# Query logits as three products of single-pass halves, with the drain, x_pre, the last matrices and the first loads in another order

### What does this kernel compute?

```python
def xattn(q, k, v, Wq, Wk, Wv, Wo, bo, g):          # q = layernorm(x), k = v = context, each (16, 256, 2048)
    qh = einsum('bcn,oc->bon', q, Wq)               # query logits: 8 heads of 64
    kh = einsum('bcn,oc->bon', k, Wk)               # key logits
    qh = softmax(qh, over a head's 64) * SCALE
    kh = softmax(kh, over n)
    context = einsum('bhdn,bhen->bhde', kh, vh)
    out = Wo @ (context^T qh) + bo
    return out / norm(out) * g * 16
x = x + xattn(layernorm(x), ctx, ctx, ...)
x = x + ffn(layernorm(x))   # maps = x_norm @ (W_res, W_pre, W_post); 50 Sinkhorn iterations on a 4x4 matrix a row;
                            # x_pre = sum of 4 streams by H_pre; y = x_pre @ W_branch; out = H_res @ streams + y * H_post
```

### What was edited?

Query logits are made by three fp32r products too: centred x is split into a high and a low part in the tiles that hold the context's parts in the key phase, ScalarE makes the high part and GpSimd the low one, and Wq is split once. The next sample's context parts wait for the query products that read these tiles, and move to later steps. The statistics, centring, y and Sinkhorn tasks move to other places: the Sinkhorn steps leave round 0 and query steps 0 to 4. The sum of a pair's exponents uses x_pre's space. In the query drain, return_pair goes ahead of attention_out, and the next sample's first key logits ahead of both. At the start the first context goes to x_sb[1], its low parts are made by VectorE, and its loads wait for nothing. In the tail the last group's matrices are made by VectorE, between the pairs of own rows.

```diff
         for i in range(NQ):
-            put(keys[(9, 11, 14, 15)[i]], "stat", b, i)
-        put(keys[16], "mean", b)
-        for ct in range(CT):
-            for i in range(NQ):
-                put(keys[(18, 19, 21, 23, 24, 25, 26, 27)[ct * NQ + i]], "center", b, ct, i)
-        put(keys[17], "shift", b)
+            put(keys[8 + i], "stat", b, i)
+        put(keys[14], "mean", b)
+        for i in range(NQ):
+            for ct in range(CT):
+                put(keys[16 + CT * i + ct], "center", b, ct, i)
+        late = keys[25:] + [("Q", b, i) for i in range(STEPS)]
+        for i in range(NQ):
+            put(late[i if i < 3 else 7], "x half", b, i, 0)
+            for ct in range(CT):
+                put(late[1 + CT * i + ct], "x half", b, i, 1 + ct)
+        if b == 0:
+            put(keys[20], "wq", b)
+        put(keys[15], "shift", b)
         if b:
             put(keys[13], "load x_t", b)
         if b + 1 < NB:
-            put(keys[25], "load", b + 1)
+            put(keys[29], "load", b + 1)
             for i in range(NQ):
-                put(keys[28 + i] if i < 2 else ("Q", b, 3 * i - 3), "ctx", b + 1, i, -1)
+                put(keys[28 + i] if i < 2 else ("Q", b, 4 * i - 1), "ctx", b + 1, i, -1)
                 for ph in range(1 + CT):
-                    put(("Q", b, 3 * i + ph), "ctx", b + 1, i, ph)
+                    put(("Q", b, 4 * i + 4 + ph), "ctx", b + 1, i, ph)
         if b:
-            put(keys[7], "pre", b - 1, 0)
-            put(keys[8], "pre", b - 1, 1)
-            put(keys[9], "pre", b - 1, 2)
+            put(keys[12], "pre", b - 1, 0)
+            put(keys[13], "pre", b - 1, 1)
+            put(keys[14], "pre", b - 1, 2)
             for ct in range(CT):
                 for ph in range(6):
-                    put(keys[((10, 12, 13, 14, 15, 16), (18, 20, 21, 22, 23, 24))[ct][ph]], "y", b - 1, ct, ph)
+                    put(keys[((15, 16, 20, 21, 22, 23), (22, 24, 28, 29, 30, 31))[ct][ph]], "y", b - 1, ct, ph)
     put(TAIL, "norm", NB - 1)
     put(TAIL, "logits", NB - 1)
...
-        free = [place for place in order_of_places[starts[gr]:starts[gr + 1] - 8] if place[0] != "A"]
-        free = free[:SINK * 8 // 7]
+        free = [place for place in order_of_places[starts[gr]:starts[gr + 1] - 8]
+                if place[0] == "B" and place[2] or place[0] == "Q" and place[2] >= 5]
+        free = free[:SINK]
         for n in range(SINK):
             put(free[n * len(free) // SINK], "sink", gr)
...
+        put(TAIL, "own first", n)
+    last_made = 0
+    for n, upto in enumerate((0, 4, 7, len(MIX_TILES[LAST]))):
         put(TAIL, "own", n)
-    for n in range(len(MIX_TILES[LAST])):
-        put_mix(TAIL)
-        if n % 3 == 2:
-            put(TAIL, "own store", n // 3)
-    for n in range(len(MIX_TILES[LAST]) // 3, CT * STREAMS // 2):
+        for k in range(last_made, upto):
+            put(TAIL, "last matrix", known - len(MIX_TILES[LAST]) + k)
         put(TAIL, "own store", n)
+        for _ in range(last_made, upto):
+            put(TAIL, "mix", mixed)
+            mixed += 1
+            put_loads(TAIL)
+        last_made = upto
...
+        in_h, in_l = (sb(f"in_{h}", [P, CT, N], F32R) for h in "hl")
         stage = [sb(f"stage{i}", [P, CT, BANK]) for i in range(2)]
...
-        chain_t = sb("chain_t", [P, C])
+        on = sb("on", [P, 2, C])
+        chain_raw, chain_t = on[:, 0, :], on[:, 1, :]
         chain_m = sb("chain_m", [P, P])
         merged = sb("merged", [P, DT, C])
         q_sb = [sb(f"q_sb{i}", [P, 2, HID]) for i in range(QB)]
-        on = sb("on", [P, 2, C])
         x_pre = sb("x_pre", [P, COLS])
         pre_t = sb("pre_t", [P, COLS])
...
-        qhalf = sb("qhalf", [P, 2 * HEADS, DIM_HEAD // 2])
+        qhalf = x_pre[:].rearrange("p (h d) -> p h d", d=DIM_HEAD // 2)
...
+        def staged(b, i):
+            return stage[i % 2][:] if b else x_sb[1][:, :, i * BANK:(i + 1) * BANK]
...
                 (wv[:], wv_t.rearrange("(t p) o -> p t o", p=P)),
                 (wo[:], wo_t.rearrange("(t p) o -> p t o", p=P)),
...
             def load_ctx(b, i):
-                n = b * NQ + i
+                n = (b - 1) * NQ + i
                 if n >= 2:
                     w.wait_ge(s_cl, (n - 1) * CT)
-                elif n:
+                elif n == 1:
                     w.wait_ge(s_wkl, 1)
-                nc.sync.dma_start(stage[i % 2][:],
+                nc.sync.dma_start(staged(b, i),
                                   ctx[b].rearrange("(t p) n -> p t n", p=P)[:, :, quarter(i)]).then_inc(s_ctx[i], 16)
...
                 if b:
                     w.wait_ge(s_x[i], b * 16)
+                if b == 1:
+                    w.wait_ge(s_cl0, NQ)
...
                     w.wait_ge(s_wkl, 1)
-                    w.wait_ge(s_cl, (b * NQ + i + 1) * CT)
+                    if b:
+                        w.wait_ge(s_cl, ((b - 1) * NQ + i + 1) * CT)
+                    else:
+                        w.wait_ge(s_cl0, i + 1)
                     if b and i < 2:
                         w.wait_ge(s_qsub, (b - 1) * NT + NT - 1 + i)
                     elif b:
                         w.wait_ge(s_scl, ((b - 1) * PAIRS + PAIRS - 3 + i) * 2)
                 cols = slice(dt * P, (dt + 1) * P)
                 for ct in range(CT):
-                    nc.tensor.matmul(big[i], wk_h[:, ct, cols], ctx_h[:, ct, quarter(i)], start=ct == 0, stop=False)
-                    nc.tensor.matmul(big[i], wk_h[:, ct, cols], ctx_l[:, ct, quarter(i)], start=False, stop=False)
-                    t = nc.tensor.matmul(big[i], wk_l[:, ct, cols], ctx_h[:, ct, quarter(i)], start=False, stop=ct == CT - 1)
+                    nc.tensor.matmul(big[i], wk_h[:, ct, cols], in_h[:, ct, quarter(i)], start=ct == 0, stop=False)
+                    nc.tensor.matmul(big[i], wk_h[:, ct, cols], in_l[:, ct, quarter(i)], start=False, stop=False)
+                    t = nc.tensor.matmul(big[i], wk_l[:, ct, cols], in_h[:, ct, quarter(i)], start=False, stop=ct == CT - 1)
                 t.then_inc(s_kl, 1)
...
                     w.wait_ge(s_kexp, kl_count(b, DT - 1, i))
-                w.wait_ge(s_cent, (b + 1) * CT * NQ)
-                w.wait_ge(s_small[8], 16)
+                w.wait_ge(s_wql, 1)
+                w.wait_ge(s_xl, (b * NQ + i // PER + 1) * CT)
+                at = slice(i * P, (i + 1) * P)
                 for ct in range(CT):
-                    t = nc.tensor.matmul(big[i % 2], x_sb[b % 2][:, ct, i * P:(i + 1) * P], wq[:, ct, :], start=ct == 0,
-                                         stop=ct == CT - 1)
+                    nc.tensor.matmul(big[i % 2], in_h[:, ct, at], wq_h[:, ct, :], start=ct == 0, stop=False)
+                    nc.tensor.matmul(big[i % 2], in_h[:, ct, at], wq_l[:, ct, :], start=False, stop=False)
+                    t = nc.tensor.matmul(big[i % 2], in_l[:, ct, at], wq_h[:, ct, :], start=False, stop=ct == CT - 1)
                 t.then_inc(s_ql, 1)
             def query_transpose(b, i):
...
-                        w.wait_ge(s_blk, n + 1)
+                        if n < last_group:
+                            w.wait_ge(s_blk, n + 1)
+                        else:
+                            w.wait_ge(s_lastblk, n - last_group + 1)
...
                         key_context(b, DT - 1, 2 * i + 1)
+                    if b + 1 < NB and i in (17, 19, 21, 23):
+                        key_logits(b + 1, 0, (17, 19, 21, 23).index(i))
+                    if i >= NT and i % 2 == 0 and i < NT + 10:
+                        return_pair(b, (i - 10) // 2)
                     if 5 <= i < NT + 5:
                         attention_out(b, i - 5)
-                    if i >= 10 and i % 2 == 0 and i < NT + 10:
+                    if 10 <= i < NT and i % 2 == 0:
                         return_pair(b, (i - 10) // 2)
-                    if b + 1 < NB and i in (16, 17, 21, 23):
-                        key_logits(b + 1, 0, (16, 17, 21, 23).index(i))
                     if 4 <= i < NT + 4:
...
             w = Passed(e)
+            w.wait_ge(s_wkh, 1)
+            nc.vector.tensor_tensor(wk_l[:], stage[1][:], f32(wk_h[:]), ALU.subtract).then_inc(s_wkl, 1)
+            for i in range(NQ):
+                w.wait_ge(s_ch, i + 1)
+                nc.vector.tensor_tensor(in_l[:, :, quarter(i)], staged(0, i), f32(in_h[:, :, quarter(i)]),
+                                        ALU.subtract).then_inc(s_cl0, 1)
             w.wait_ge(s_small[0], 16)
...
+            def last_matrix(n):
+                k = n % LOADS
+                w.wait_ge(s_mixld[k], (n // LOADS + 1) * 48)
+                w.wait_ge(s_const, CONSTS)
+                nc.vector.tensor_tensor(mix_w[k][0:ONES, :, :], mix_mask[0:ONES, :].unsqueeze(2).broadcast_to([ONES, TOK, STREAMS]),
+                                        mix_co[k][0:ONES, :].unsqueeze(1).broadcast_to([ONES, TOK, STREAMS]),
+                                        ALU.mult).then_inc(s_lastblk, 1)
```

(73 more changed lines are left out.)

### What does the profiler show before the change?

The page is one execution under the profiler, slowest core; times in us unless marked ns, Lnnn a source line. Parts: engine busy times, 40 slices in busy tenths (PEclk is TensorE's granted clock), DMA queues, the critical chain, the costliest instruction groups (busy, mean ns, idle before and its releaser), DMA issues.

```text
span 2836.7 us, 34124 instructions
## 1 busy us (share of the span) xinstructions
PE 2528.3 (89%) x11492; PEld 1838.4 (65%) x11492; DVE 1715.8 (60%) x4226; ACT 1103.8 (39%) x2374; POOL 921.2 (32%) x870
## 2 busy tenths in 40 slices
PE   6989899999989899998989989898998989989853
PEld 5777777777666677666667666666766667666510
DVE  2444534446766757455674867634687685876685
ACT  2434334434333333434334343343433334343322
POOL 2433415060513315061340605224062250521412
PEclk9999999999999999999999999999999999999976
DMA  6112121212112121423323222232323414231254
GB/s 214 45 64 93 60 90 45 94 40 97 52 56 93 60 82 38 136 78 108 123 75 120 84 91 69 84 125 68 126 78 106 124 49 139 77 107 36 80 164 136
DMA packets 200140, 255.65 MB, mean 90 GB/s; under 512 B 43550, under 2 KB 109854, under 8 KB 199966
## 3 DMA queue, kind: packets, MB, share of 16 engines
q1 hardware_dynamic: 199966, 253.47, 28.4%
HBM read 177.53 MB, written 75.89 MB: 89 GB/s over the span
## 4 chain that ended last, share of the span: by engine, by line
PE 72%; DVE 17%; ACT 3%; issue 3%; POOL 2%; DMA 1%; SPq 0%; DVEq 0%; POOLq 0%; ACTq 0%
PE big L666 15%; PE kc_bank L609 15%; PE big L641 13%; PE tb L651 4%; PE tb L708 4%; PE tb L595 3%; PE big L583 3%; PE big L585 3%; PE big L584 3%; PE tb L719 3%; PE misc L688 3%; DVE stats L838 2%; ACT turned L1199 2%; PE kc_bank L685 1%; DVE ska L1015 1%
## 5 line engine op out<-in xcount | busy, mean ns | idle before, releaser
L1199 ACT COPY turned<-tb 128x512 f32<-128x512 f32 x512 | 297.6, 586 | 937.0 <-PE tb L651 660.0
L666 PE MATMUL big<-merged,turned 128*128 128x256 f32 x2048 | 492.9, 383 | 62.4 <-ACT turned L1199 61.0
L609 PE MATMUL kc_bank<-ctxt,turned 128*128 128x256 f32 x2048 | 492.2, 385 | 32.5 <-ACT turned L1199 32.5
L666 PEld LDWEIGHTS big<-merged,turned 128*128 128x128 f32 x2048 | 380.9, 190 | 207.8 <-issue 124.8
L641 PE MATMUL big<-wq,x_sb 128*128 128x512 f32 x1024 | 486.5, 600 | 5.9 <-DVE q_sb L908 5.1
L609 PEld LDWEIGHTS kc_bank<-ctxt,turned 128*128 128x128 f32 x2048 | 379.0, 194 | 89.4 <-issue 46.4
L1414 POOL TENSOR_TENSOR ctx_l<-stage,ctx_h 128x512 fp32r<-128x512 f32 x128 | 164.1, 1283 | 602.5 <-ACT ctx_h L1234 602.5
L1444 POOL TENSOR_TENSOR q_sb<-q_sb,qsum 128x1024 f32<-128x1024 f32 x128 | 243.4, 1901 | 272.8 <-DVE qsum L920 272.8
L811 DVE TENSOR_REDUCE kmax<-big 128x1 f32<-128x512 f32 x256 | 174.6, 686 | 225.9 <-PE big L585 224.9
L719 PE MATMUL tb<-mix_ld,mix_w 121*96 121x512 f32 (+2 forms) x324 | 192.0, 692 | 105.1 <-POOL mix_w L1426 85.6
L641 PEld LDWEIGHTS big<-wq,x_sb 128*128 128x128 f32 x1024 | 181.5, 192 | 157.4 <-issue 146.8
(11 more groups left out here) (137 smaller groups left out, 3692.8 us busy)
## 6 DMA issues: line engine op xcount, KB each, us to landing
mix_ld<-streams SPq DMA_DIRECT2D x157, 240.0 KB
stage<-in_ctx SPq DMA_DIRECT2D x64, 512.0 KB, 5.8
ctxt<-in_ctx_t SPq DMA_DIRECT2D x64, 512.0 KB, 6.4
x_sb<-in_x SPq DMA_DIRECT2D x64, 512.0 KB, 6.3
x_tr<-in_x_t SPq DMA_DIRECT2D x64, 512.0 KB, 6.7
streams<-x_sb SPq DMA_DIRECT2D x64, 512.0 KB, 2.8
out<-mix_out SPq DMA_DIRECT2D x157, 192.0 KB, 2.2
streams<-y_sb SPq DMA_DIRECT2D x32, 256.0 KB, 2.0
```

Of the source, the lines that this page charges most:

```text
L609: t = nc.tensor.matmul(kc_bank[:, 0:C], turned[n % 3][:, j * P:(j + 1) * P], ctxt[:, nt, :], start=nt == 0, stop=nt == NT - 1)
L666: t = nc.tensor.matmul(big[2 + p % 2][:, half], turned[n % 3][:, dt * P:(dt + 1) * P], merged[:, dt, :], start=dt == 0, stop=dt == DT - 1)
L1199: nc.scalar.copy(turned[k % 3][:], tb[n % 2][:]).then_inc(s_tba, 1)
```

### How fast was the old version?

| | |
|---|---|
| time, median of 3 runs | 2837.36 us (2836.42 to 2837.56) |
| the profiled execution: its own time | 2838.41 us |
| the profiled execution: its span | 2836.7 us, mean granted clock 0.961 |
| TensorE matmuls busy | 2528.3 us (89%) |
| VectorE busy | 1715.8 us (60%) |
| ScalarE busy | 1103.8 us (39%) |
| GpSimd busy | 921.2 us (32%) |
| chain that ended last | TensorE 72%, VectorE 17%, ScalarE 3%, issue 3%, GpSimd 2%, DMA 1% |
| query logits, matmuls busy | 486.5 us in 1024 instructions |
| key logits, matmuls busy | 250.6, 208.4 and 208.0 us in 3 x 512 instructions |

### What did the forecast say?

The prediction took TensorE to bound the kernel in the query steps. From 2837 us it took 65 (product), 12 (start), 12 (tail) and 2 (drain), giving 2746, plus 3 for splitting: 2749 us, with 2716 to 2785 holding it 8 times in 10.

### Did it help?

New time over old: 0.9592, so faster.

| | before | after |
|---|---|---|
| time, median | 2836.89 us (2834.55 to 2837.56, 4 runs) | 2719.66 us (2718.61 to 2723.15, 4 runs) |
| ratio after to before | | 0.9592, 95% interval 0.958 to 0.9604 |
| span of the profiled execution, mean granted clock | 2836.7 us, 0.961 | 2717.5 us, 0.958 |

A forecast was written before the change was run, and what follows sets the result against it.

The forecast's parts named there:

- The product saves 0.34 us a tile: Query steps: six split products take 1.38 us instead of 1.72, so each of 256 query tiles costs 0.34 us less, 87 us in all.
- A quarter of it is lost to VectorE and 65 us remain: Query steps: VectorE has hardly any slack in a 3.54 us step, so of the product's 87 us some 65 remain.
- The Sinkhorn steps only as a cost: Query steps that keep Sinkhorn steps: these stand closer together on VectorE, counted within the quarter of the gain taken away.
- GpSimd can take the low halves: GpSimd, busy 28.63 of 40 us in query steps, gets the low halves of x, most of them in the last key round.
- The 3 us put back for the splitting work: Last key round: making the halves of x costs 3 us, added back to the forecast sum.
- The start gains 12 us: Kernel start: first key logits, at 33.39 us behind loads whose waits now go, come about 12 us earlier.
- The tail gains 12 us: Tail: last group's matrices, made between the pairs, let most mixing run earlier than after the 31.55 us wait; about 12 us.
- The drain's order gives 2 us: Query drain: its new order gives perhaps 2 us in all.
- The way to the slower side: Query steps: VectorE's denser Sinkhorn steps stretch each of 256 to 4.4 us, giving 2939 us; chance of slower 0.03.

### Why the prediction held in its total and missed in its largest term

**The main cause.** The largest single part of the 117 us, 48 us, comes from where the Sinkhorn steps no longer stand; the split product is the second, with 30. With the Sinkhorn places of before put back alone, the changed kernel took 2767.55 us, 48 more than its 2719.66. With the query product put back alone to f32, it took 2749.73 us, 30 more. The first key logits start 12.1 us earlier, and from the first of the last sample's own rows to the end the kernel takes 37.7 us and not 50.7, 13 less (read from the two traces, not run by themselves). With the drain's old order it took 2725.65 us, 6 more, which is hardly clear of the noise. These are 109 of 117; they interact, and each was measured with all the others in place, so that the sum is no proof that nothing else counts. The new places of the statistics, centring, y and the context's parts were not tried by themselves.

**The product saves 0.34 us a tile: nearly right.** A steady query step went from 3.88 to 3.56 us, 0.32 less. The six products take 1.49 us and not the forecast 1.38, a saving of 0.23; the other 0.09 comes from the transposes ahead of them, where 0.35 us now pass until the next product and 0.44 passed before.

**A quarter of it is lost to VectorE and 65 us remain: this step failed.** 30 us remained. With the product put back alone to f32, TensorE was busy for 2523.1 us and idle for 225.5; in the changed kernel it is busy for 2462.5 and idle for 255.0. So 61 us of its work went and not 87, and half of those came back as waiting. The loss to VectorE that was forecast did come: TensorE waits 17.0 us for VectorE to empty a query bank, against 2.1 with the f32 product, 11.6 of them in samples 12 to 15, where a group's 116 Sinkhorn steps share the places of two samples and not of four. Elsewhere query steps ran at TensorE's pace beside them (the query stretch of sample 5 took 55.58 us, that of sample 2, which has none, 55.59), and all query stretches together were 52 us shorter than with the f32 product.

What the prediction left out is the drain, the stretch from a sample's last query product to the next sample's second round of keys. In the samples with Sinkhorn steps the work of the other engines isn't done when TensorE has finished its products; it is waited for in the drain. All drains together were 21 us longer than with the f32 product: TensorE idled for 114.7 us in them against 103.5, and was busy for 497.5 us against 487.2 with the same work at a lower granted clock (0.89 against 0.95 in sample 8). Over the whole kernel its waits for the returned rows of x went from 32.9 to 46.0 us. That the Sinkhorn steps make the difference is read from the pair of samples 2 and 5, which kept 4.1 and 2.8 us of the product's gain, query stretch and drain together (in sample 8, where finished samples are mixed too, the query stretch was 3.9 us shorter and the drain 4.0 longer); no run took those steps away.

**The Sinkhorn steps only as a cost: the step that was missing.** The prediction counted their denser places against the change. It didn't ask what the places were worth that they left. In two stretches TensorE waits for VectorE's next result, though VectorE is far from full. In key round 0 a Sinkhorn step stands ahead of round 1's maxima: giving these places back took the key rounds from 958 to 1003 us and the kernel to 2742.47 us. In query steps 0 to 4 it stands between the links of the chain that merges the context: giving those back took the query stretches from 924 to 969 us and the kernel to 2776.39 us, of which 27 us come from two drains where mixing collided with it. Put from query step 5 on, the same steps cost the query stretch of sample 5 nothing. They aren't free there: with all Sinkhorn places of before, key rounds and query stretches took 75 us more, but the drains 24 less, and the tail 3 less. Of the 48 us, 36 are TensorE's idle time (291.0 us against 255.0) and 12 the same matmuls taking longer, at a mean granted clock of 0.948 against 0.958.

**GpSimd can take the low halves: right, as far as tested.** With no halves made and an f32 product the kernel took 2752.56 us, and 2749.73 with the halves made. The 3 us put back for the splitting work are not seen. No run shows what the halves cost beside the shorter product.

**The start gains 12 us: right.** 33.39 us became 21.26.

**The tail gains 12 us: right by the traces, and not to be seen in the tail's length.** From the first own row on it is 13.0 us shorter; VectorE makes the matrices between pairs, GpSimd has no work left there, and the wait of 31.55 us for a matrix is one of 17.34. But TensorE ended its products of x's last returned rows 44.9 us after the last query product and not 32.1, and the way from the last query product to the end stayed at 191.8 us, from 192.6. With the f32 product, with the old Sinkhorn places and with the old drain order that way was 188.0, 188.6 and 186.6 us, so the lost time is in part already counted in what these three are worth. In the 44.9 us TensorE was idle for 11.4 us and busy for 33.5 at a granted clock of 0.82, in the 32.1 before idle for 5.4 and busy for 26.7 at 0.99. VectorE waits there 6.3 us for a logarithm that stands behind a copy on ScalarE, which waits for transposes; these stand behind TensorE's wait for x's rows, and behind eight products that took 3.76 us where they take 1.89 at full clock. The timeline after, in that drain:

```profile
2537.73 1.08 PE L716 MATMUL kc_bank<-ident,x_tr 128*128 128x128 f32 x4 [5.00 <-POOL x_tr L1523]
...
2540.17 3.76 PE L697 MATMUL big<-merged,turned 128*128 128x256 f32 x8
2543.72 1.02 PE L682 MATMUL tb<-ident,q_sb 128*128 128x128 f32 x4
2544.78 0.59 ACT L1252 COPY turned<-tb 128x512 f32<-128x512 f32 x1 [5.33 <-PE tb L682]
2545.26 0.22 ACT L1336 ACTIVATE skr<-skb 128x16 f32<-128x16 f32 x1
...
2545.58 0.18 DVE L1068 TENSOR_TENSOR skv<-skv,skr 128x16 f32<-128x16 f32 x1 [6.29 <-ACT skr L1336]
```

**The drain's order gives 2 us: too small.** It gives 3.8 us in each of samples 0 to 3, but loses 3.3 in each of samples 8 and 9, and gives 6 in all.

**The way to the slower side**, query steps of 4.4 us through denser Sinkhorn steps, did not come: the query stretch of sample 5 took 55.58 us, as that of sample 2, and the slowest, that of sample 13, took 64.4 us for 15 steps, 4.3 each, where it took 71.1 before. The two errors, 35 us too much for the product and 48 us not counted for the places, largely cancelled, which was luck. The time came 29 us under the forecast of 2749, and 4 us above the low end of its range.

### What carries over to other kernels?

An engine's share of a long window says whether it keeps up on average; whether a side task may stand in a place is read from what the engine must deliver next, and to whom. So ask of a task that moves not only what it costs where it goes, but what waited behind it where it was. When TensorE gets faster in one stretch of a software pipeline, look for the gain in the drain behind it before booking it.

### What did the runs show of the hardware?

A short VectorE instruction that writes 128x2 elements takes far longer beside GpSimd's long ones. Timeline after: a maximum with a constant, on 128x2 elements, while GpSimd multiplies, and another one alone.

```profile
2534.41 1.90 POOL L1506 TENSOR_TENSOR q_sb<-q_sb,qsum 128x1024 f32<-128x1024 f32 x1 [5.10 <-DVE qsum L962]
2534.80 1.54 DVE L970 TENSOR_SCALAR nrm<-nrm 128x2 f32<-128x2 f32 x1
...
2560.13 0.17 DVE L970 TENSOR_SCALAR nrm<-nrm 128x2 f32<-128x2 f32 x1 [5.16 <-ACT squares L1268]
```

It ends with GpSimd's instruction, 1.54 us against 0.17. Of these 128 instructions, the 96 that begin while GpSimd runs one take 1137 ns on average, the other 32 take 169. Before, 85 began so, and the mean of all 128 was 708 ns; it is 895 now. GpSimd's added work alone doesn't make that rise: with the same work and the f32 product the mean was 755. The Trainium skill, "SBUF — State Buffer", Who interferes with whom, has the two engines share a port pair that the one which issues first holds for its whole instruction, while the other is blocked; the common end of the two agrees with it. In the tail before, it was GpSimd that was held: its four matrices of 120x96 elements, 0.35 us each by the median, took 16.24 us beside VectorE's own rows, one of them 15.3. That is longer than any one of VectorE's instructions there, of 0.74 us each on average.

Idle time can be paid twice in key round 1. With the Sinkhorn steps in key round 0 as well, TensorE waited 7.2 us there in sample 5, and the two products of the context behind the wait took 6.06 us, where they take 3.46 in the next round; the granted clock of those key rounds was 0.90 against 0.97 in the changed kernel. With the steps in query steps 0 to 4 instead, the wait was 3.0 us, about as in the changed kernel (2.9), and yet the products took 6.39 us against 3.34. Windows of the 18 us behind that wait, first with the steps in query steps 0 to 4, then of the changed kernel:

```profile
772.00:790.00 18.00, 17.77 (x75) 14.82 (x76) 12.24 (x37) 9.57 (x21) 0.69 (x1) 0.82 0.00 1
```

```profile
767.00:785.00 18.00, 17.60 (x91) 14.79 (x92) 14.41 (x44) 11.94 (x25) 0.69 (x1) 1.00 0.01 1
```

The granted clock was 0.82 against 1.00, part of it at the lower of its two levels (1.2 and not 2.4 GHz): nearly the same wait, with nearly the same busy time ahead of it, cost some 3 us in one kernel and nothing in the other. What decides it stays open.
